# Exponentials of the cumulated sizes made once, the mask moved into the difference product, another loop order

## Chip, cores and metric

The kernel runs on one core of a Trainium2 chip. The metric is the device time of one launch in microseconds; shown is the median of three runs. The core has five engines that run their own instruction streams and wait for each other through semaphores: TensorE (PE, with its weight loads shown apart as PEld), VectorE (DVE), ScalarE (ACT), GpSimd (POOL) and SyncE (SP), which here issues nearly all DMA transfers.

## The reference

The input is `u`, 8 sequences of 1024 tokens with 128 channels. The block is a Mamba-2 layer (a chunked state-space scan) followed by a small mixture of experts, each with layer norms around it:

```python
x = x + _layernorm(_attn_ref(_layernorm(x)))      # the scan
x = x + _layernorm(_ffn_ref(_layernorm(x)))       # 8 experts, top 2, and a shared one

# inside the scan
zxbcdt = u @ in_proj_w                            # z, x, B, C and dt
xBC = _silu(_causal_conv1d(xBC, conv_w, conv_b))  # 4 taps
dt = softplus(dt + dt_bias);  A = -exp(A_log)
A_cum = cumsum(dt * A)                            # inside a chunk
L = exp(A_cum[l] - A_cum[s]) for s <= l, else 0
Y_diag = ((C B^T) * L) (x * dt)
states = decayed sums of B (x * dt)
Y_off = C states * exp(A_cum)                     # what the earlier chunks left
```

`A_cum` is the cumulated size. Two exponentials of it are needed for each pair of token tile and head: `L`, a 128 by 128 matrix with a causal mask, and `exp(A_cum)`, one row of 128 numbers that every partition needs.

## The kernel before, in words

Tokens are handled in 64 tiles of 128, eight (TPS) to a sequence. A tile is one chunk of the scan. The kernel writes out by hand, in four lists, the order in which every engine works; each engine walks through the same list and does only its own part of each step.

- FIRST (up to about 90 us) normalises and turns the whole input, projects sequence 0, and makes all step sizes and cumulated sizes (`sizes` 0 to 4). Step `casts` on POOL makes bf16 copies of constants. SP then fills the constant rows of `csl` and `csr` (L428, L429), and, once DVE has split the cumulated sizes in three bf16 parts, writes these to a DRAM scratch `cs_rows` (L433) and reads them back as rows with `load_rows` (L442, L446).
- STEPS runs seven times, once for each sequence s = 0 to 6. It scans sequence s, projects and convolves sequence s + 1, and finishes the output projection and norm of the sequences before. "Body s" below is one round of it.
- LAST scans sequence 7 and begins the experts; PAIR runs the rest of the experts.

The steps that matter here:

- `exp k` makes both exponentials of tile k. PE fills two PSUM banks with three products of 512 columns: L1260 broadcasts the cumulated sizes to all partitions (`first3` holds three rows of ones), L1261 gives the differences, and L1262 adds the mask to them (identity times `maskb`). ACT turns both banks into `LE[:, k, 0:2, :]` with one exponential of 1024 columns (L570). The next `exp` on PE waits for it (`exp_done`).
- `chunk k`: PE turns x and multiplies B by C (L1269 to L1275); DVE makes `Xdt` (L967) and multiplies it into slot 1 of `LE` (L974); POOL makes `Sd` (L738), multiplies C into slot 0 of `LE` (L766, after `exp_done`), and makes `Xw` (L773).
- `state k`: PE adds up the state (L1282) and the output of the tile (L1291); DVE takes both out (L994 and L1000).
- `job`: one projection of 128 columns (L1309), taken out by ACT (L581, or L585 with a Silu for z); `conv` 0 to 11: the taps on DVE (L986), three to a channel group; `silu`: L589.
- `outproj`, `square`, `sum`, `ms`, `chain`, `newton`, `apply`, `x1`, `back`, `logits`: output projection, norm (statistics and first guess on DVE, Newton steps L814 to L817 on POOL), residual, and router logits (L1346).

Of the kernel before, what the change touches and what calls it, by code (L numbers as in the profile page):

```python
# [5 lines left out]
def ssd_moe_block(nc, dram, out):  # L6
# [34 lines left out]
    WEIGH = 8  # L41

# [3 lines left out]
    with ExitStack() as ctx:  # L46
# [36 lines left out]
        first3 = sb("first3", [P, P], bf16)  # L83
# [41 lines left out]
        tri = le_flat[:, 14 * TN:14 * TN + P]  # L125
        mask_f = le_flat[:, 16 * TN:16 * TN + P]
# [10 lines left out]
        p0_half, p0_a, p0_b, p0_c, p0_y = [le_flat[:, at_p0 + k * NC:at_p0 + (k + 1) * NC] for k in range(5)]  # L137
        fixed = le_flat[:, 23 * TN:23 * TN + (H * P + P) // 2].bitcast(bf16)
# [48 lines left out]

        cs_rows = nc.dram_tensor("cs_rows", (3, NT * H * P), bf16, kind="Internal").ap()
        gd = nc.dram_tensor("gates", (NP, PT * NE, P), f32, kind="Internal").ap()

        names = """started first_consts consts consts_cast zeroed fixed_in rows_out
# [7 lines left out]
        S = {n: sem(n) for n in names}  # L199
        cs_in = [sem(f"cs_in{k}") for k in range(2)]  # L200
# [8 lines left out]
        def wait(eng, name, value):  # L209
# [14 lines left out]
            ('chunk', 1), ('conv', 1), ('state', 0), ('square', 1), ('exp', 4), ('conv', 2), ('sum', 1),  # L224
            ('chunk', 2), ('outproj', 1), ('ms', 1), ('chain', 1), ('exp', 5), ('job', 1), ('conv', 3), ('exp', 6),
            ('newton', 1), ('state', 1), ('conv', 4), ('exp', 7), ('apply', 1), ('conv', 5),
            ('chunk', 3), ('state', 2), ('silu', 0), ('job', 4), ('back', 0), ('state', 3), ('gate', 0), ('job', 2),
            ('chunk', 4), ('exp', 8), ('x1', 1), ('conv', 6), ('outproj', 0), ('square', 0), ('conv', 7),
            ('chunk', 5), ('silu', 1), ('sum', 0), ('conv', 8), ('exp', 9), ('state', 4), ('ms', 0), ('chain', 0),
            ('job', 3),  # L230
            ('chunk', 6), ('conv', 9), ('exp', 10), ('conv', 10), ('logits', 0), ('conv', 11), ('newton', 0),
            ('state', 5), ('silu', 2),
            ('chunk', 7), ('apply', 0), ('job', 5), ('x1', 0), ('state', 6), ('silu', 3), ('back', 1), ('exp', 11),
            ('state', 7), ('logits', 1), ('gate', 1),
# [155 lines left out]
        def _(sp):  # L390
# [56 lines left out]

            load_rows(0, 0)
            load_rows(0, 1)

            def emit(s, par, scan, proj, prev, only=None):
                for what, k in steps(scan, proj, prev, only):
                    if what == "x1":
                        g = (s - k) * 2 + k
                        sp.wait_ge(S["x1_done"], g + 1)
                        sp.dma_start(x_all[:, g * MT:(g + 1) * MT, :], on[:, k, :, :]).then_inc(x1_saved[k], 16)
                    elif what == "chunk" and proj and k in (0, 3):
                        half = min(k, 1)
                        sp.wait_ge(S["de_done"], s * TPS + (half + 1) * TPS // 2)
                        sp.wait_ge(cs_in[half], (s + 1) * 64)  # L460
                        load_rows(s + 1, half)

# [60 lines left out]
        def _(act):  # L523
# [8 lines left out]
            def sizes(k):  # L532
# [9 lines left out]
                if k == 3:  # L542
# [145 lines left out]
        def _(pool):  # L688
# [5 lines left out]
            nc.gpsimd.memset(csl[:, :, :], 0.0).then_inc(S["zeroed"], 1)  # L694
            nc.gpsimd.memset(csr[:, :, :], 0.0).then_inc(S["zeroed"], 1)
            nc.gpsimd.memset(first3[:, :], 0.0).then_inc(S["zeroed"], 1)
            pool.wait_ge(S["zeroed"], 7)

            def casts():
# [4 lines left out]
                nc.gpsimd.tensor_copy(first3[0:3, :], rows_f[0:3, H * P:H * P + P]).then_inc(S["consts_cast"], 1)  # L704
                nc.gpsimd.tensor_copy(identb[:, :], ident[:, :]).then_inc(S["consts_cast"], 1)
                nc.gpsimd.tensor_copy(maskb[:, :], mask_f).then_inc(S["consts_cast"], 1)
# [35 lines left out]
            def emit(s, par, scan, proj, prev, only=None):  # L742
                for what, k in steps(scan, proj, prev, only):
# [14 lines left out]
                    elif what == "chunk":  # L758
                        if 2 <= k < TPS:
                            decay_state(s, k - 1)  # L760
                        if k >= 1:

                            pool.wait_ge(S["exp_done"], T + 1)
# [436 lines left out]
        def _(pe):  # L1200
# [3 lines left out]
            def sizes(k):  # L1204
# [25 lines left out]
            def emit(s, par, scan, proj, prev, only=None):  # L1230
                for what, k in steps(scan, proj, prev, only):
# [18 lines left out]
                    elif what == "exp":  # L1250
# [4 lines left out]
                        if T == 0:  # L1255
# [3 lines left out]
                        wait(pe, "exp_done", T)  # L1259
                        mm(exp_bank[:, 0, :], first3[:, :], csr[:, j, :], start=True, stop=True)  # L1260
                        mm(exp_bank[:, 1, :], csl[:, j, :], csr[:, j, :], start=True, stop=False)  # L1261
                        mm(exp_bank[:, 1, :].rearrange("p (h l) -> p h l", h=H), identb[:, :],  # L1262
                           maskb[:, :].unsqueeze(1).to_broadcast([P, H, P]),
# [199 lines left out]
```

## Time and profile before

| | |
|---|---|
| median of 3 runs | 620.23 us (620.02 to 621.52) |
| the profiled execution, and its span | 621.33 us, 619.1 us |
| PE, PEld, DVE, ACT, POOL busy | 84%, 57%, 72%, 62%, 56% |

The page cuts the span in 40 equal slices. A digit is a share in tenths; PEclk is the clock granted to TensorE, where 9 is near its upper level of 2.4 GHz and 5 its lower level of 1.2 GHz.

```profile
PE   0779357979989889989989989986996899999993
DVE  5681508769879779779779779778775677777655
PEclk9996559989999999999999999997997999999998
DMA  9500000000000000000000000000601667666641
```

The first six slices are FIRST, the next twenty-one the seven bodies, then come LAST and the experts. DMA does next to nothing between the load of the input and the experts.

### The profile page before, as it was taken

How to read it: one execution, taken by the hardware profiler on the slowest of the kernel's cores; microseconds unless marked ns; L12 is line 12 of the kernel's file. 1: busy time of each engine (PE TensorE's matmuls, PEld its weight loads, DVE VectorE, ACT ScalarE, POOL GpSimd, SP SyncE). 2: the span in 40 equal slices, each digit the busy share in tenths (PEclk: the TensorE clock that was granted, in tenths of full speed). 3: DMA queues.
4: the chain of work that ended last, by engine and by line, in shares of the span. 5: the costliest groups of instructions: out<-in, count | busy, mean ns of one | idle time of the engine just before them, and what ended most of it. 6: DMA issues, size and time to landing. Idle time of an engine off the chain costs nothing.

```text
span 619.1 us, 10825 instructions
## 1 busy us (share of the span) xinstructions
PE 521.0 (84%) x3390; PEld 355.8 (57%) x3390; DVE 448.0 (72%) x1311; ACT 385.1 (62%) x609; POOL 347.8 (56%) x799
## 2 busy tenths in 40 slices
PE   0779357979989889989989989986996899999993
PEld 0558114646656656656656656664774577777773
DVE  5681508769879779779779779778775677777655
ACT  0773546765876876876876876884334565565652
POOL 5852004546656656656656656657866355555443
PEclk9996559989999999999999999997997999999998
DMA  9500000000000000000000000000601667666641
GB/s 249 115 2 7 13 6 2 1 20 3 19 20 3 19 19 4 19 20 3 19 20 3 19 20 3 18 19 3 156 18 40 140 154 173 157 146 146 160 109 51
DMA packets 35971, 32.69 MB, mean 53 GB/s; under 512 B 7131, under 2 KB 25356, under 8 KB 35915
## 3 DMA queue, kind: packets, MB, share of 16 engines
q1 hardware_dynamic: 34667, 31.53, 20.4%
q10 hardware_dynamic: 1248, 0.48, 0.3%
q8 instruction: 27, 0.44, 0.3%
q14 instruction: 29, 0.24, 0.1%
HBM read 23.05 MB, written 4.65 MB: 45 GB/s over the span
## 4 chain that ended last, share of the span: by engine, by line
PE 43%; DVE 25%; POOL 11%; ACT 10%; issue 9%; DMA 2%; SPq 1%; POOLq 0%; DVEq 0%; ACTq 0%
DVE xbc L986 10%; PE proj L1309 8%; PE proj L1363 8%; PE sx_bank L1390 5%; PE ys_bank L1291 4%; PE ys_bank L1390 4%; DVE st L887 3%; DVE LE L974 3%; POOL xn_tile L792 2%; ACT LE L570 2%; DVE Xdt L967 2%; ACT L570 2%; PE ys_bank L1282 1%; PE tail_bank L1247 1%; DVE mv L890 1%
## 5 line engine op out<-in xcount | busy, mean ns | idle before, releaser
L986 DVE SCALAR_TENSOR_TENSOR xbc<-proj,cw,xbc 128x1021 f32<-128x1021 f32 (+2 forms) x90 | 115.0, 1278 | 13.3 <-ACT xbc L581 11.9
L1309 PE MATMUL proj<-xT_all,w_in 128*128 128x512 f32 x180 | 93.5, 644 | 15.8 <-DVE xbc L986 15.2
L773 POOL TENSOR_TENSOR Xw<-Xdt,dec_all 128x256 f32<-128x256 f32 x56 | 34.4, 614 | 125.6 <-DVE Xdt L967 125.6
L570 ACT ACTIVATE LE<-exp_bank 128x1024 f32<-128x1024 f32 x64 | 65.6, 1024 | 23.4 <-PE exp_bank L1262 23.2
L644 ACT ACTIVATE exp_bank<-proj,b 128x512 f32<-128x512 f32 x64 | 42.4, 663 | 48.5 <-PE proj L1363 37.3
L766 POOL TENSOR_TENSOR LE<-LE,xbc 128x512 f32<-128x512 f32 x56 | 71.3, 1273 | 0.0
L1363 PE MATMUL proj<-xT_all,w 128*128 128x512 f32 x128 | 64.0, 599 | 1.8 <-ACT exp_bank L644 1.7
L581 ACT ACTIVATE xbc<-proj,cb,cw 128x1024 f32<-128x1024 f32 x30 | 36.2, 1205 | 39.7 <-PE proj L1309 39.7
L1309 PEld LDWEIGHTS proj<-xT_all,w_in 128*128 128x128 f32 x180 | 32.8, 199 | 45.9 <-issue 24.8
L1291 PE MATMUL ys_bank<-LE,Xdt 128*64 128x128 f32 x512 | 52.6, 290 | 0.3 <-DVE gbuf L1000 0.3
L994 DVE TENSOR_TENSOR St<-ys_bank,Sd 128x256 f32<-128x256 f32 x48 | 20.2, 421 | 42.1 <-PE ys_bank L1291 35.9
L967 DVE TENSOR_TENSOR Xdt<-sx_bank,dt_all 128x256 f32<-128x256 f32 x64 | 26.8, 418 | 29.0 <-PE sx_bank L1271 28.1
L1000 DVE SCALAR_TENSOR_TENSOR gbuf<-xbc,dskip,ys_bank 128x128 f32<-128x128 f32 x128 | 38.2, 340 | 9.2 <-PE ys_bank L1291 9.1
L1291 PE MATMUL ys_bank<-LE,St 128*64 128x128 f32 x448 | 44.4, 277 | 0.0
L974 DVE TENSOR_TENSOR LE<-LE,sx_bank 128x512 f32<-128x512 f32 x64 | 43.3, 677 | 0.0
L1291 PEld LDWEIGHTS ys_bank<-LE,Xdt 128*64 128x64 f32 x512 | 29.1, 138 | 22.7 <-issue 17.4
L1282 PE MATMUL ys_bank<-Xw,Btok 128*128 128x256 f32 x112 | 36.3, 406 | 5.0 <-POOL Xw L773 5.0
L1390 PEld LDWEIGHTS sx_bank<-w,LE 128*128 128x128 f32 x240 | 32.0, 201 | 11.1 <-issue 11.1
L1260 PE MATMUL exp_bank<-csr,first 128*128 128x512 bf16 x64 | 25.4, 397 | 12.3 <-ACT LE L570 6.9
L1390 PE MATMUL sx_bank<-w,LE 128*128 128x128 f32 x240 | 34.9, 291 | 0.1
L738 POOL TENSOR_TENSOR Sd<-St,tot_all 128x256 f32<-128x256 f32 x48 | 29.4, 613 | 9.4 <-DVE St L994 6.2
L1390 PEld LDWEIGHTS ys_bank<-w,xbc 128*128 128x128 f32 x224 | 28.8, 192 | 10.1 <-issue 7.4
(210 smaller groups left out, 1297.5 us busy)
## 6 DMA issues: line engine op xcount, KB each, us to landing
zs<-gates SPq DMA_DIRECT2D x16, 512.0 KB, 5.7
LE<-gates SPq DMA_DIRECT2D x16, 512.0 KB, 6.5
x_all<-in_u SPq DMA_DIRECT2D x16, 256.0 KB, 5.7
x_all<-on SPq DMA_DIRECT2D x16, 256.0 KB, 2.3
out_dram<-LE SPq DMA_DIRECT2D x15, 256.0 KB, 2.4
csl<-cs_rows SPq DMA_DIRECT2D x48, 4.0 KB
w<-in_W SPq DMA_DIRECT2D x2, 256.0 KB
w_in<-in_in_proj_w ACTq DMA_DIRECT2D x1, 386.0 KB, 4.2
```

The costliest lines, as they stand in the source:

```text
L570: nc.scalar.activation(LE[:, k % TPS, :, :], exp_bank[:, :, :], ACT.Exp).then_inc(S["exp_done"], 1)
L644: nc.scalar.activation(hbuf[j % 2], src[:, :], ACT.Gelu, bias=b1[:, j:j + 1]).then_inc(S["gelu_done"], 1)
L766: nc.gpsimd.tensor_tensor(e, e, xbc[:, par, NCONV - 1, tile_of(k)].unsqueeze(1) .to_broadcast([P, H, P]), ALU.mult).then_inc(S["ch_done"], 1)
L967: nc.vector.tensor_tensor(Xdt[:, k % 2, :].rearrange("p (h d) -> p h d", h=H), sx_bank[:, P:P + INTER].rearrange("p (h d) -> p h d", h=H), ...
L974: nc.vector.tensor_tensor(m, m, sx_bank[:, 0:P].unsqueeze(1).to_broadcast([P, H, P]), ALU.mult).then_inc(S["m_done"], 1)
L986: nc.vector.scalar_tensor_tensor(y, seq_cols[pair_of(s, JOBS.index(c))][:, 0:SEQ - late], cw[:, c, i:i + 1], y, ALU.mult, ALU.add).then_in ...
L1000: last = nc.vector.scalar_tensor_tensor(gbuf[:, c, tile_of(k)], xbc[:, par, c, tile_of(k)], dskip[:, c:c + 1], ys_bank[:, c * P:(c + 1) * ...
L1282: mm(ys_bank[:, INTER:2 * INTER], Btok[:, k % 2, :], Xw[:, k % 2, :], start=True, stop=True)
L1291: last = mm(ys_bank[a * HD:(a + 1) * HD, c * P:(c + 1) * P], lhs, LE[:, k, 1 - part, h * P:(h + 1) * P], start=(part == 0), stop=(part == ...
L1309: last = mm(seq_pair[pair_of(s, k)][:, m, :], w_in[:, col:col + P], xT_all[:, at:at + MW], start=True, stop=True)
L1363: last = mm(bank[:, :], w1[:, j * P:(j + 1) * P], src, start=True, stop=True)
L1390: mm(o, hg[q][j][:, tile_of(t)], w2[:, j, :], start=(j == 0), stop=False)
```

## The change

- `exp(A_cum)` is made once for all tiles. In `sizes` 4 ACT takes the exponential of the turned cumulated sizes (`e_first`), SP writes it to a new DRAM scratch `e_rows`, and `load_e` broadcasts it to slot 0 of `LE` on all 128 partitions, half a sequence at a time: 0.75 MB for tiles 1 to 3, 1 MB for tiles 4 to 7. The next sequence's half is asked for after `state` 3 and after `state` 7. POOL waits for the transfer (`e_in`), no longer for `exp_done`.
- The broadcast product L1260 is gone. The mask sits in the spare rows 15 to 127 of the difference product: `csl` gets rows of a triangle there, `csr` rows of the mask. Only the first 14 columns of each head still need the product with the identity (4 times 14 columns).
- ACT's exponential covers 512 columns, and two PSUM banks take turns: PE waits for the exponential before the last.
- SP fills the spare rows by nine more transfers, each of 113 rows, behind the nine it had. They need two casts more. PE waits for all eighteen before the first `exp`.
- Three memsets at the start go. STEPS gets another order; LAST and FIRST keep theirs.

```diff
+        e_first = le_flat[:, 15 * TN:16 * TN]
+        trib = le_flat[:, 17 * TN:17 * TN + P // 2].bitcast(bf16)
...
         STEPS = [
             ('job', 0),
             ('chunk', 0), ('conv', 0),
...
+            ('chunk', 1), ('square', 1), ('conv', 1), ('state', 0), ('exp', 4), ('sum', 1), ('conv', 2),
+            ('chunk', 2), ('outproj', 1), ('exp', 5), ('ms', 1), ('job', 1), ('chain', 1), ('conv', 3), ('state', 1),
+            ('exp', 6), ('newton', 1), ('exp', 7), ('conv', 4), ('apply', 1), ('conv', 5), ('exp', 8),
+            ('chunk', 3), ('state', 2), ('silu', 0), ('job', 4), ('state', 3), ('gate', 0), ('job', 2),
+            ('chunk', 4), ('back', 0), ('x1', 1), ('conv', 6), ('square', 0),
+            ('chunk', 5), ('sum', 0), ('exp', 9), ('conv', 7), ('state', 4), ('outproj', 0), ('silu', 1), ('conv', 8),
+            ('ms', 0), ('chain', 0), ('job', 3),
+            ('chunk', 6), ('exp', 10), ('conv', 9), ('conv', 10), ('newton', 0), ('exp', 11), ('logits', 0),
+            ('conv', 11), ('apply', 0), ('state', 5),
+            ('chunk', 7), ('silu', 3), ('job', 5), ('state', 6), ('back', 1), ('x1', 0), ('silu', 2), ('state', 7),
+            ('gate', 1), ('logits', 1),
...
-            sp.wait_ge(S["consts_cast"], 1)
+            sp.wait_ge(S["consts_cast"], 3)
             for j in range(TPS):
                 sp.dma_start(csr[3:3 + 3 * H, j, :], fixed[3:3 + 3 * H, 0:H * P]).then_inc(S["fixed_in"], 16)
...
+            sp.dma_start(csl[NSIZE:P, :, :], trib[NSIZE:P, :].unsqueeze(1).to_broadcast([P - NSIZE, TPS, P])
+                         ).then_inc(S["fixed_in"], 16)
+            for j in range(TPS):
+                sp.dma_start(csr[NSIZE:P, j, :].rearrange("p (h l) -> p h l", h=H),
+                             maskb[NSIZE:P, :].unsqueeze(1).to_broadcast([P - NSIZE, H, P])).then_inc(S["fixed_in"], 16)
             sp.wait_ge(S["pre_dve"], 17)
...
+            sp.wait_ge(S["pre_exp"], 6)
+            sp.dma_start(e_rows[0, :].rearrange("(a r l) -> r a l", a=2, l=P),
+                         e_first.rearrange("p (a l) -> p a l", a=2)).then_inc(S["e_out"], 16)
             sp.wait_ge(S["rows_out"], 48)
+            sp.wait_ge(S["e_out"], 16)
...
+            def load_e(s, half):
+
+                HT = TPS // 2
+                lo = 1 - half
+                at = (s * TPS + half * HT + lo) * (H * P)
+                src = e_rows[:, at:at + (HT - lo) * H * P].rearrange("o (t n) -> o t n", n=H * P)
+                sp.dma_start(LE[:, half * HT + lo:(half + 1) * HT, 0, :], src.to_broadcast([P, HT - lo, H * P])
+                             ).then_inc(e_in[half], 16)
...
+                if k == 4:
+                    act.wait_ge(S["pre_dve"], 14)
+                    nc.scalar.activation(e_first, tail_bank[:, 0:TN], ACT.Exp).then_inc(S["pre_exp"], 1)
...
-                        nc.scalar.activation(LE[:, k % TPS, :, :], exp_bank[:, :, :], ACT.Exp).then_inc(S["exp_done"], 1)
+                        nc.scalar.activation(LE[:, k % TPS, 1, :], exp_bank[:, k % 2, :], ACT.Exp).then_inc(S["exp_done"], 1)
...
-                    pe.wait_ge(S["fixed_in"], 16 * (TPS + 1))
+                    pe.wait_ge(S["fixed_in"], 32 * (TPS + 1))
...
-                        wait(pe, "exp_done", T)
-                        mm(exp_bank[:, 0, :], first3[:, :], csr[:, j, :], start=True, stop=True)
...
+                        wait(pe, "exp_done", T - 1)
+                        mm(exp_bank[:, k % 2, :], csl[:, j, :], csr[:, j, :], start=True, stop=False)
+                        mm(exp_bank[:, k % 2, :].rearrange("p (h l) -> p h l", h=H)[:, :, 0:NSIZE - 1], identb[:, :],
+                           maskb[:, 0:NSIZE - 1].unsqueeze(1).to_broadcast([P, H, NSIZE - 1]),
                            start=False, stop=True).then_inc(S["de_done"], 1)
```

`NSIZE` is 3 + 3 H = 15, so `P - NSIZE` is 113.

## Rows read from the trace of the kernel before

**Rows 1.** Busy time by engine in one stretch, body 4; columns in its first line.

```profile
core 0: us, PE busy (x) PEld busy (x) DVE busy (x) ACT busy (x) POOL busy (x), PEclk, DMA share, GB/s
...
272.00:318.40 46.40, 41.67 (x297) 27.70 (x295) 37.99 (x99) 34.43 (x49) 29.97 (x59) 1.00 0.04 13
```

**Rows 2.** Timeline of body 4: start, length (us), engine, line, [idle before <-releaser].

```profile
295.49 0.67 PE L1282 MATMUL ys_bank<-Xw,Btok 128*128 128x256 f32 x2 [0.73 <-POOL Xw L773]
...
310.51 3.91 DVE L986 SCALAR_TENSOR_TENSOR xbc<-proj,cw,xbc 128x1021 f32<-128x1021 f32 x3
...
314.47 1.98 PE L1309 MATMUL proj<-xT_all,w_in 128*128 128x512 f32 x4 [1.05 <-DVE xbc L986]
...
318.30 0.59 DVE L1000 SCALAR_TENSOR_TENSOR gbuf<-xbc,dskip,ys_bank 128x128 f32<-128x128 f32 x2
...
318.77 0.38 PE L1262 MATMUL exp_bank<-maskb,identb 128*128 128x512 bf16 x1
...
319.08 0.20 PEld L1291 LDWEIGHTS ys_bank<-LE,Xdt 128*64 128x64 f32 x4 [0.42 <-DVE gbuf L1000]
```

**Rows 3.** Groups of instructions, whole span: count, busy us, mean ns, idle before.

```profile
L570 ACT ACTIVATE LE<-exp_bank 128x1024 f32<-128x1024 f32 x64 | 65.6, 1024 | 23.4 <-PE exp_bank L1262 23.2
...
L570 ACT ACT_TABLE_LOAD x22 | 28.2, 1283 | 0.4
...
L615 ACT ACTIVATE xT_all<-tail_bank 128x512 f32<-128x512 f32 x16 | 9.5, 593 | 7.7 <-PE tail_bank L1339 7.3
```

**Rows 4.** Timeline of body 0, DVE and PE.

```profile
122.79 0.16 DVE L1031 TENSOR_TENSOR veps<-msb,mv 128x4 f32<-128x4 f32 x1 [1.17 <-ACT msb L601]
...
128.50 2.39 PE L1309 MATMUL proj<-xT_all,w_in 128*128 128x512 f32 x4 [2.55 <-DVE xbc L986]
```

**Rows 5.** Timeline of the beginning of LAST, ACT and DVE.

```profile
414.82 0.51 ACT L625 ACTIVATE scored<-logits 128x384 f32<-128x384 f32 x1
...
415.60 0.40 DVE L1048 TENSOR_SCALAR scored<-scored 128x384 f32<-128x384 f32 x1
```

**Rows 6.** Timeline of the end of FIRST: POOL, SP, ACT and PE.

```profile
47.72 0.71 POOL L703 CAST LE<-LE 15x640 bf16<-15x640 f32 x1
...
48.62 0.28 POOL L705 CAST identb<-ident 128x128 bf16<-128x128 f32 x1
...
48.45 6.11 SPq L428 DMA_DIRECT2D csr<-LE  x8
54.61 0.79 SPq L429 DMA_DIRECT2D csl<-LE  x1
74.74 1.44 SPq L433 DMA_DIRECT2D cs_rows<-LE  x3
77.45 0.26 SPq L442 DMA_DIRECT2D csr<-cs_rows  x1
...
76.70 2.94 ACT L589 ACTIVATE xbc<-xbc 128x1024 f32<-128x1024 f32 x3
...
80.36 0.58 PE L1260 MATMUL exp_bank<-csr,first 128*128 128x512 bf16 x1 [4.61 <-DMA csl<-cs_rows]
...
89.32 3.42 PE L1309 MATMUL proj<-xT_all,w_in 128*128 128x512 f32 x4
```

**Rows 7.** SP's DMA queue in five stretches: packets, MB, share of 16 engines.

```profile
q1 hardware_dynamic: 27, 0.01, 3.4%
...
q1 hardware_dynamic: 66, 0.02, 2.7%
...
q1 hardware_dynamic: 219, 0.10, 4.5%
...
q1 hardware_dynamic: 816, 0.20, 57.9%
...
q1 hardware_dynamic: 203, 0.00, 5.9%
```

**Rows 8.** DMA issues of the experts' gates, broadcast in 2 KB rows: size, time to landing.

```profile
LE<-gates SPq DMA_DIRECT2D x16, 512.0 KB, 6.5
```

More of the change, by code:

```diff
@@ L41, in ssd_moe_block @@
     WEIGH = 8
+    NSIZE = 3 + 3 * H
     u_v = dram["u"].rearrange("s (t p) d -> p (s t) d", p=P)
@@ L185, in second_in @@
             return [sx_bank, ys_bank][(g + 1) % 2] if g else proj_bank[1]
+        e_rows = nc.dram_tensor("e_rows", (1, NT * H * P), f32, kind="Internal").ap()
         cs_rows = nc.dram_tensor("cs_rows", (3, NT * H * P), bf16, kind="Internal").ap()
         gd = nc.dram_tensor("gates", (NP, PT * NE, P), f32, kind="Internal").ap()
-        names = """started first_consts consts consts_cast zeroed fixed_in rows_out
+        names = """started first_consts consts consts_cast zeroed fixed_in rows_out e_out
             p0_chain p0_newton p0_tr p0_evac p0_dt pre_exp pre_dve pre_pe
@@ L199, in ssd_moe_block @@
         S = {n: sem(n) for n in names}
+        e_in = [sem(f"e_in{k}") for k in range(2)]
         cs_in = [sem(f"cs_in{k}") for k in range(2)]
@@ L223, in ssd_moe_block @@
             ('chunk', 0), ('conv', 0),
[L224 to L234, printed above, removed]
+            ('chunk', 1), ('square', 1), ('conv', 1), ('state', 0), ('exp', 4), ('sum', 1), ('conv', 2),
[9 more added lines that the diff above has]
+            ('gate', 1), ('logits', 1),
         ]
@@ L446, in load_rows @@
                     sp.dma_start(csl[3 + H * k:3 + H * k + H, to, :], src).then_inc(cs_in[half], 16)
+            def load_e(s, half):
[5 more added lines that the diff above has]
+                             ).then_inc(e_in[half], 16)
             load_rows(0, 0)
             load_rows(0, 1)
+            sp.wait_ge(S["p0_tr"], NM)
+            sp.wait_ge(S["consts_cast"], 6)
+            sp.wait_ge(S["fixed_in"], 32 * (TPS + 1))
+            load_e(0, 0)
+            load_e(0, 1)
             def emit(s, par, scan, proj, prev, only=None):
@@ L461, in emit @@
                         load_rows(s + 1, half)
+                    elif what == "state" and proj and k % (TPS // 2) == TPS // 2 - 1:
+                        half = k // (TPS // 2)
+                        sp.wait_ge(S["c_done"], s * TPS + k + 1)
+                        sp.wait_ge(e_in[half], (s + 1) * 16)
+                        load_e(s + 1, half)
             def of_pair(i):
@@ L693, in _ @@
             nc.gpsimd.memset(hs[:, :, :], 0.0).then_inc(S["zeroed"], 1)
[L694 to L697, printed above, removed]
+            pool.wait_ge(S["zeroed"], 4)
             def casts():
@@ L703, in casts @@
                 nc.gpsimd.tensor_copy(fixed[0:3 + 3 * H, :], rows_f[0:3 + 3 * H, :]).then_inc(S["consts_cast"], 1)
[L704 removed]
+                nc.gpsimd.tensor_copy(trib, tri).then_inc(S["consts_cast"], 1)
+                nc.gpsimd.tensor_copy(maskb[:, :], mask_f).then_inc(S["consts_cast"], 1)
                 nc.gpsimd.tensor_copy(identb[:, :], ident[:, :]).then_inc(S["consts_cast"], 1)
[L706 removed]
                 for c in range(2):
@@ L761, in emit @@
                         if k >= 1:
-                            pool.wait_ge(S["exp_done"], T + 1)
+                            half = k // (TPS // 2)
+                            if k == 1 or k == TPS // 2:
+                                pool.wait_ge(e_in[half], (s + 1) * 16)
                             pool.wait_ge(S["xbc_ready"], (s + 1) * NCONV)
@@ L1258, in emit @@
                             wait(pe, "z_done", max([c - NCONV + 1 for c in odd if c >= NCONV], default=0))
-                        wait(pe, "exp_done", T)
-                        mm(exp_bank[:, 0, :], first3[:, :], csr[:, j, :], start=True, stop=True)
-                        mm(exp_bank[:, 1, :], csl[:, j, :], csr[:, j, :], start=True, stop=False)
-                        mm(exp_bank[:, 1, :].rearrange("p (h l) -> p h l", h=H), identb[:, :],
-                           maskb[:, :].unsqueeze(1).to_broadcast([P, H, P]),
+                        wait(pe, "exp_done", T - 1)
+                        mm(exp_bank[:, k % 2, :], csl[:, j, :], csr[:, j, :], start=True, stop=False)
+                        mm(exp_bank[:, k % 2, :].rearrange("p (h l) -> p h l", h=H)[:, :, 0:NSIZE - 1], identb[:, :],
+                           maskb[:, 0:NSIZE - 1].unsqueeze(1).to_broadcast([P, H, NSIZE - 1]),
                            start=False, stop=True).then_inc(S["de_done"], 1)
```

1 line of the change is left out of this document (removed).

## Prediction

> **What bounds the kernel now.** I read four views in this order. First the page's slices: the bodies are uniform, with no DMA, and the start runs at TensorE's lower clock. Then one body by engine: in 46.4 us PE is busy 41.7, DVE 38.0, ACT 34.4 and POOL 30.0 [rows 1]. All four are near their limit and none is at it, so the shares don't tell what a saved product is worth. So third the chain of waits through one body, with the timeline beside it. In body 4 it runs so. DVE works without a gap from `chunk 0` to the statistics of `chain 1`; POOL's Newton steps, its norm and its part of `chunk 3` follow; PE waits for that `Xw` before `state 3` (295.49) [rows 2]. From there DVE works again without a gap to the end of `conv 11`, whose three taps take 3.91 us (310.51) [rows 2], and PE has waited for these when it starts job 5 (314.47) [rows 2]. Then come `state 6`, `state 7`, `logits`, and job 0 of the next body. Last I read the end of FIRST and SP's queue, since the change puts its new work there.
>
> **The change part by part: the bodies.** An `exp` loses its first product and most of its third. One 512-column product takes a slot of about 0.22 us, so PE is spared about 0.3 us per `exp`, 2.6 us a body. ACT's exponential falls from 1024 to 512 columns, 1.024 to about 0.593 us [rows 3], 3.4 us a body. I followed the new list against the old times to see what is late next.
> - From `chunk 0` to `state 3` DVE and POOL have the same steps in the same order, so PE and ACT only wait longer for them: nothing.
> - `exp 8` now sits ahead of `silu 0` on ACT, and job 2 waits for the z that follows. ACT starts `apply 1` 16.6 us after job 0; 1.4 for it, 0.6 for `exp 8`, 0.3 for the copy, 1.28 for the table, then about 1.0 for the Silu and 0.9 for z end at 22.1. `state 3` ends at 22.4, so this is just hidden; were POOL 0.3 faster it would be the bound.
> - From `state 3` to `conv 11` DVE has the same work, with `conv 7` and `chunk 5`, `conv 8` and `state 4` exchanged: nothing.
> - After `conv 11` the list drops `exp 11` from between `back 1` and `state 7`. The chain of waits passes through its products, and one would book their 0.65 us as gain. But its last product was issued at 318.77 and DVE's part of `state 6` ended at 318.89; PE took up `state 7` at 319.08, waiting for DVE [rows 2]. The gain is 0.1 at most. ACT has now a table load, two Silus and z there, and `back 1` behind the first of them: done 45.1 us after job 0, when `logits 1` wants it at 45.4. Covered by 0.3.
> - Table loads: three to Exp and three to Silu a body in both lists. SP is moved past nothing that PE needs soon; its rows for `exp 8` come some 7 us behind the 1 MB of `load_e` and are wanted after 13.
> - The broadcast itself: 0.5 MB in such rows landed in 6.5 us with as much behind it [rows 8], so I allow 13 us for 1 MB. Asked for after `state 7`, it is wanted in `chunk 4`, some 25 us later.
> So a body gains 0 to 0.1 us; I take 0.05 for six of them, 0.3. **Body 0** differs: with no earlier sequence DVE reaches its norm sooner and waits 1.17 us for ACT [rows 4], which came late from two table loads and a 1.02 us exponential. In the new list `square 0` goes first and the exponential is halved; DVE then comes later than ACT: minus 1.2. PE stood 2.55 us before job 5 and its next matmuls took 2.39 us at a falling clock, where body 4 has 1.98 [rows 2, 4]. It will now stand about 2.0; I leave that as it is.
>
> **LAST** gets a wait: `exp 11` had left the Exp table in place, now the Silu of `silu 2` is last. The router's exponential, which started at 414.82 [rows 5], must load its table first (1.283 [rows 3]): it ends at 414.82 + 1.28 + 0.51 = 416.6. DVE took it up at 415.60, without a pause behind `chunk 0`; all that POOL and DVE do next hangs on it: plus 1.05.
>
> **The start, without the fills.** SP now waits for `e_rows` before `load_rows`. ACT's three Silus ran from 76.70 to 79.64 [rows 6]; the exponential comes behind the second, at 78.66, loads its table (1.28) and takes about 0.4: 80.35. The third of SP's row transfers took 1.75 us from issue to SP's next step (75.70 to 77.45 [rows 6]), so `load_rows` starts at 82.1 instead of 77.45, and PE's first `exp` at 85.0 instead of 80.36. Before, four `exp` took until 89.32 [rows 6], each waiting for the one ahead; with two banks and half an exponential each they take about 2.7. Job 0 starts at 87.7: minus 1.6. The removed memsets lay under DVE's first statistics: nothing.
> Sum so far: -0.3 - 1.2 + 1.05 - 1.6 = -2.05 us.
>
> **The fills.** The nine new transfers have 113 rows each: 113 x 8 packets of 256 bytes for `csl`, 8 x 113 x 4 for `csr`, 4520 in all. Spread over 16 engines they would be 5 us of work under SP's own issue time (18 x 0.76 us, from 49 to 62.8 [rows 6]), long before the rows of 74.74. The queue's counts say how transfers were spread [rows 7]. First row, 56 to 57 us: `csl`, 3 rows by 8, has 24 packets of data, and 27 are counted. Second, 88 to 92: 3 rows, and three times 4 rows by 4; 51 of data, 66 counted. Third, 48 to 57: eight times 12 rows, and the 3-row one; 120 and 219. Fourth, 75.6 to 77.1: three times 256, and 816. The surplus is 3, 3 + 3 x 4, 8 x 12 + 3 and 3 x 16: one more for each engine that took part. The engines were 3, 4, 12 and 16 for 3, 4, 12 and 128 leading rows, always with equal shares. The number 113 is prime: an equal share exists for one engine alone. That one engine can carry a whole transfer is in the fifth row, 24.8 to 26.4: 203 tiny packets at 5.9% of sixteen engines, 0.94 of one. I take it that all 4520 go through one engine.
> The Trainium skill (DMA: Bandwidth & Descriptors, "Why a DMA increments its semaphore by 16 and not by 1") has this as a rule: the engines are the largest count up to 16 that divides the leading sizes, and 127 partitions give one. The counts above agree for 3, 4, 12 and 128; no row shows a prime above 16. By the opposite rule, as many as there are rows, the sum would stop at -2.05.
> Price of a packet [rows 7]: 0.579 x 16 x 1.5 us / 816 = 17.0 ns (256 bytes, sixteen engines full); 0.034 x 16 x 1 / 27 = 20.1 (256 bytes, three engines, SBUF to SBUF); 0.027 x 16 x 4 / 66 = 26 (mixed, nearly idle); 0.059 x 16 x 1.6 / 203 = 7.4 (a few bytes). A long stream of 256 bytes on a full engine is nearest to the first: 17.0.
> The same skill page ("Why small descriptors are slow (HBM only)") has 11 cycles for a 256-byte descriptor, at the fabric's 850 MHz 13 ns; by that estimate the forecast would be 653. The full engines of the trace stand above it.
> The time: two casts more put SP's start at 48.95, behind eight transfers and one (6.11 + 0.79 [rows 6]) the first fill is issued at 55.9 to 56.7 and flows from 57.3, as the first `csl` transfer, issued by 55.4, has its packets after 56.0. 4520 x 17.0 ns = 76.8 us: until 134.1. PE waits for all 18 before `exp 8`, and SP's row transfers, a sixteenth of each on that engine, stand behind the fills: 0.9 more, 135.0. `load_rows` then starts at 135.1 instead of 82.1: **plus 53.0**. Nothing covers it, since every engine has run out of FIRST by then.
> Sum: -2.05 + 53.0 = +51 us. The profiled execution took 621.33 us with 2.2 around its span of 619.1, and lies 1.1 above the median; added to the median, 620.2 + 51 = **671**.
>
> **The rivals.**
> - A, the fills spread over many engines: the steps above without them, 618.2. For it: 113 rows can be shared unevenly. Against: no count shows an uneven share.
> - B, the fills spread, and the removed work of PE is on the path after all: 0.65 us a body and 1.0 more in ACT's middle stretch, 7 x 1.65 less, 607; half of it, 613. Against it is DVE's unbroken work.
> - C, the fills spread, and TensorE's clock falls in each body, since PE does 2.6 us less and stands up to 1.3 us ahead of `state 3`, where `back 0` filled part of the time. Its price is body 0's: job 5 and `state 6` took 1.7 us longer: 6 x 1.7, 628. Against: body 4 stands 1.05 and 0.73 us at the upper clock throughout [rows 1, 2].
> - D, the broadcast lands later than 25 us after its issue: then POOL's part of `chunk 4` waits in each body, 5 us for each 5 us of lateness, 650 and more. The 6.5 us speak against it.
>
> **How the numbers follow.** One engine, 671: 0.80. Its price per packet sets its range: 11 ns (between 7.4 and 17, nearer to the middle) gives 645, 24 ns (near the 26) gives 705. These bounds hold nearly all of that case and with it the 8 in 10, so the range stops there. A: 0.13, of which 0.08 under 618.4. B: 0.03. C: 0.03. D: 0.01. A change of 0.3%, 1.9 us, is about what a measurement of this kernel can tell from none. Faster: 0.08 + 0.03, rounded to 0.11; same: 0.05; slower: 0.84.
>
> **What would show it.** After: DMA share at 0.06 from 57 to 134 us, hardly any engine busy from 80 on, the first `exp` at 138 waiting for the fills, then bodies 46.3 us long. If the stretch is there with another length, the price per packet was wrong. If the share is high for 5 us and gone, it is A. If bodies differ from 46.3 by more than 0.2, my walk through the list missed a wait; if LAST doesn't show DVE waiting 1.05 us for L625, the table was there.

## The result, and the profile after

The changed kernel takes 658.25 us (median of 6 runs, 656.82 to 662.59), the kernel before 620.41 us (6 runs, 619.56 to 623.40): ratio 1.0615, 95% interval 1.0574 to 1.0656. The forecast was 671 with a range from 645 to 705. The profiled execution of the changed kernel took 656.82 us with a span of 655.0 us, 35.9 us more than before. Its page, in the same 40 slices:

```profile
PE   0887300378788978888888898887897899999994
DVE  6662400088679778877977987797678477777755
PEclk9986655599899999999999999998799699999997
DMA  9400000301201210210112012012240646666551
```

In slices six and seven, 82 to 115 us, neither PE nor DVE does anything to speak of. SP's queue from the first fill on (start, length, line):

```profile
55.98 0.68 SPq L435 DMA_DIRECT2D csl<-LE  x1
56.70 56.95 SPq L438 DMA_DIRECT2D csr<-maskb  x8
113.69 7.36 SPq L442 DMA_DIRECT2D cs_rows<-LE  x3
121.10 0.47 SPq L445 DMA_DIRECT2D e_rows<-LE  x1
123.11 0.27 SPq L455 DMA_DIRECT2D csr<-cs_rows  x1
```

SP issues the fills from 55.98 on, and `load_rows` starts at 123.11 where it started at 77.45 [rows 6]. The issue itself stands: the chain of waits (start, length, what) has nearly the same piece for each fill from the third on, and one more before the second row transfer:

```profile
56.70 12.28 SPq L438
...
69.03 6.25 SPq L438
...
107.37 6.28 SPq L438
...
113.69 6.34 SPq L442
```

PE waits for what comes behind (its waits from 60 to 130 us; total, times, longest), and then starts job 0:

```profile
PE exp_bank L1294 <- DMA csl<-cs_rows: 50.5, 1, 50.5
```

```profile
128.08 2.46 PE L1342 MATMUL proj<-xT_all,w_in 128*128 128x512 f32 x4
```

Between 70 and 80 us the queue's count (packets, MB, share of 16 engines) is

```profile
q1 hardware_dynamic: 709, 0.18, 8.0%
```

That is 10 us / 709 = 14.1 ns from one packet to the next. The share says 0.080 x 16 = 1.28 engines, more than one, so the records of packets on the one engine overlap: one lasts 0.080 x 16 x 10 us / 709 = 18.1 ns, but the next begins before it ends.

**Where the 35.9 us come from**, by the starts of PE's work in both traces:

| stretch | before | after | difference |
|---|---|---|---|
| start to job 0 of body 0 | 89.32 | 128.08 | +38.76 |
| body 0 | 46.32 | 44.31 | -2.01 |
| bodies 1 to 6 | 278.05 | 275.11 | -2.94, 0.49 each |
| LAST to the end | 205.4 | 207.5 | +2.1 |

Body 4, in a stretch as in [rows 1], and its timeline as in [rows 2]:

```profile
310.20:356.00 45.80, 39.15 (x287) 26.36 (x288) 37.64 (x98) 30.85 (x48) 29.86 (x58) 1.00 0.15 54
```

```profile
330.85 0.67 PE L1315 MATMUL ys_bank<-Xw,Btok 128*128 128x256 f32 x2 [1.16 <-POOL Xw L807]
...
345.48 3.91 DVE L1020 SCALAR_TENSOR_TENSOR xbc<-proj,cw,xbc 128x1021 f32<-128x1021 f32 x3
...
349.44 1.98 PE L1342 MATMUL proj<-xT_all,w_in 128*128 128x512 f32 x4 [0.77 <-DVE xbc L1020]
...
353.92 0.44 PE L1324 MATMUL ys_bank<-LE,Xdt 128*64 128x128 f32 x4 [0.45 <-DVE gbuf L1034]
```

PE is 2.5 us less busy and ACT 3.6 us, and the body, from one job 0 to the next, is 0.5 us shorter. By the starts in the chain of waits, job 0 to `state 3` takes 20.65 us (before 20.67), `state 3` to `conv 11` 14.63 (before 15.02), `conv 11` to job 5 3.96 (before 3.96), job 5 to the next job 0 6.57 (before 6.69). The 0.39 in the middle is new to me; the 0.12 at the end, where PE now waits 0.45 us for DVE in place of working on `exp 11`, is the "0.1 at most" of the forecast. In LAST ACT loads its table, and DVE waits:

```profile
448.59 1.28 ACT L660 ACT_TABLE_LOAD   x1
449.88 0.52 ACT L660 ACTIVATE scored<-logits 128x384 f32<-128x384 f32 x1
...
450.44 0.36 DVE L1082 TENSOR_SCALAR scored<-scored 128x384 f32<-128x384 f32 x1 [0.94 <-ACT scored L660]
```

### The profile page after: what moved, and what is told of

It is laid out like the page before. It is cut to its first block, busy times and chain, and to the rows that moved or that the text cites. A ratio compares the mean times of both kernels' runs of the same rounds, so it can differ in the third digit from the quotient of the medians.

```text
span 655.0 us, 10699 instructions
## 1 busy us (share of the span) xinstructions
PE 501.0 (76%) x3326; PEld 349.4 (53%) x3326; DVE 446.2 (68%) x1311; ACT 360.4 (55%) x612; POOL 342.9 (52%) x796
## 4 chain that ended last, share of the span: by engine, by line
PE 35%; DVE 30%; POOL 12%; SPq 11%; issue 7%; ACT 2%; DMA 1%; POOLq 0%; DVEq 0%; ACTq 0%
DVE xbc L1020 12%; SPq L438 9%; PE proj L1342 7%; PE proj L1396 7%; PE sx_bank L1423 5%; DVE st L921 4%; PE ys_bank L1423 4%; PE ys_bank L1324 4%; DVE LE L1008 3%; DVE Xdt L1001 2%; POOL xn_tile L826 2%; DVE gbuf L1034 2%; DVE mv L924 2%; PE ys_bank L1315 1%; POOL LE L800 1%
## 5 line engine op out<-in xcount | busy, mean ns | idle before, releaser
L605 ACT ACTIVATE LE<-exp_bank 128x512 f32<-128x512 f32 x64 | 36.4, 596 | 55.8 <-PE exp_bank L1295 55.4
L1294 PE MATMUL exp_bank<-csr,csl 128*128 128x512 bf16 x64 | 23.0, 394 | 54.4 <-DMA csl<-cs_rows 50.5
L1315 PE MATMUL ys_bank<-Xw,Btok 128*128 128x256 f32 x112 | 37.6, 418 | 9.7 <-POOL Xw L807 7.0
L1294 PEld LDWEIGHTS exp_bank<-csr,csl 128*128 128x128 bf16 x64 | 6.3, 98 | 62.5 <-issue 59.6
L644 ACT ACTIVATE on<-tail_bank,shift,rst 128x128 f32<-128x128 f32 x64 | 24.1, 456 | 26.5 <-POOL shift L820 26.5
```

The source lines that it names most:

```text
L1315: mm(ys_bank[:, INTER:2 * INTER], Btok[:, k % 2, :], Xw[:, k % 2, :], start=True, stop=True)
```

## Experiments

The theory: 113 rows can be cut in equal shares for one DMA engine only, so 4520 packets follow one another there, and all else of the change is worth a few us. The rivals: the packets or SP's issuing are slow whatever the rows; the loop order or the broadcast have a part in it. Lines of "SP's queue" and "counts" below are the views shown above.

**The same fills, cut in 112 rows and 1.**

`N16` is 127, and takes the place of `P` in the nine transfers; two follow for row 127:

```diff
+            N16 = NSIZE + (P - NSIZE) // 16 * 16
+            sp.dma_start(csl[NSIZE:N16, :, :], trib[NSIZE:N16, :].unsqueeze(1).to_broadcast([N16 - NSIZE, TPS, P])
...
+            sp.dma_start(csl[N16:P, :, :], trib[N16:P, :].unsqueeze(1).to_broadcast([P - N16, TPS, P])
+                         ).then_inc(S["fixed_in"], 16)
+            sp.dma_start(csr[N16:P, :, :].rearrange("p j (h l) -> p (j h) l", h=H),
+                         maskb[N16:P, :].unsqueeze(1).to_broadcast([P - N16, TPS * H, P])).then_inc(S["fixed_in"], 16)
```

> The changed kernel with the same bytes filled, but the 113 rows cut in 112 and 1: nine transfers of 112 rows and two of one row, eleven in place of nine. Theory (equal shares, so 113 rows lie on one DMA engine): 112 rows can lie on 16 engines, 7 rows each; the two of one row have 8 and 32 packets. The fills are done under SP's own issue time, before the rows of about 75 us; SP's first load_rows starts at about 82.1 instead of 123.1 us, and the time is 658.25 - 41.0 = 617.2 (616 to 618.5), 0.5% under the kernel before. In the page the DMA share is well over 0.1 for a few us from 56 on, and not 0.08 up to 120. Rival (the 4520 small packets themselves, or the way SP issues them, take the 63 us, whatever the rows): still 657 to 660.

Measured: 616.92 us (615.27 to 618.43), ratio to before 0.9935 (95% interval 0.9909 to 0.9961, as in all that follow). SP's queue, and the count from 59 to 60 us:

```profile
58.01 5.53 SPq L439 DMA_DIRECT2D csr<-maskb  x8
...
82.73 0.26 SPq L460 DMA_DIRECT2D csr<-cs_rows  x1
```

```profile
q1 hardware_dynamic: 775, 0.19, 97.3%
```

One row taken out of each transfer gives back 41.3 us, and the kernel is then 0.65% faster than before. The eight fills are issued in 5.5 us. Note the price with sixteen engines full (share 97.3%): 16 x 1 us / 775 = 20.6 ns from packet to packet on each, where the lone engine took 14.1.

**A cut at 106 and 7.** The same edit with `N16 = NSIZE + 106`.

> As the run before, but the cut is at 106 and 7 rows. 106 is 2 x 53. Theory (the engines are the largest number up to 16 that divides the rows): two engines carry the large transfers, 106 x 40 = 4240 packets at 14 ns over 2 are 29.7 us, then 280 packets over 7 engines, 0.6: the fills end at about 87.6 instead of 120 us. load_rows starts 3.1 later, as in the changed kernel, at 90.7: 617.2 + 8.6 = 626 (624 to 628). SP stands about 3 us at each of the large transfers in place of 6.3. Rival (only a count with no divisor at all falls to one engine, others are spread unevenly): as with 112 and 1, 617. Rival (packets, not engines): 658.

Measured: 626.00 us in one run, as forecast. SP's queue, and the count from 60 to 80 us:

```profile
56.76 26.48 SPq L439 DMA_DIRECT2D csr<-maskb  x8
```

```profile
q1 hardware_dynamic: 2841, 0.72, 15.9%
```

Twice the pace: 7.04 ns from packet to packet, 14.1 on each of two engines; SP stands 2.9 to 3.0 us at each. It is the divisor that counts, not primes as such.

**The kernel before with nine such transfers.** They write zeros over rows that hold zeros, and PE waits for them too.

```diff
+            R = 3 + 3 * H
+            sp.dma_start(csl[R:P, :, :], first3[R:P, :].unsqueeze(1).to_broadcast([P - R, TPS, P])
+                         ).then_inc(S["fixed_in"], 16)
+            for j in range(TPS):
+                sp.dma_start(csr[R:P, j, :].rearrange("p (h l) -> p h l", h=H),
+                             first3[R:P, :].unsqueeze(1).to_broadcast([P - R, H, P])).then_inc(S["fixed_in"], 16)
```

> The kernel before with nine transfers of 113 rows alone: zeros from rows 15 to 127 of first3 to the same rows of csl and csr, which hold zeros already, in the place where the changed kernel fills; PE waits for them too. All else is the kernel before. Theory: 4520 packets of 256 bytes on one engine at 14.0 ns are 63.2 us, from 56.9 to 120.1 us; the cs_rows and load_rows follow, load_rows at about 122.3 instead of 77.45: plus 44.9, so 665 (662 to 668). Rival (the fills are slow in the changed kernel for another reason, such as the broadcast or the new wait for e_rows): 620 to 626.

Measured: 666.11 us in one run, 45.7 over the kernel before. SP's queue stands exactly as in the changed kernel:

```profile
56.14 56.95 SPq L435 DMA_DIRECT2D csr<-first  x8
```

So the transfers do it alone. The packets of the whole span count the engines. Of the kernel before, this one, the changed kernel, and the cuts at 112 and at 106:

```profile
q1 hardware_dynamic: 34667, 31.53, 20.4%
```

```profile
q1 hardware_dynamic: 39196, 32.69, 19.7%
```

```profile
q1 hardware_dynamic: 46892, 47.50, 26.5%
```

```profile
q1 hardware_dynamic: 47051, 47.50, 28.0%
```

```profile
q1 hardware_dynamic: 46915, 47.50, 27.5%
```

The nine transfers add 4529 to the kernel before: 4520 of data and 9 more, one for each engine of each transfer, so one engine each. The cut at 106 has 23 more than the changed kernel: 9 x 2 + 2 x 7 - 9. The cut at 112 has 159 more: 9 x 16 - 9 = 135, and 24 for its two transfers of one row; 8 + 16 would be these spread over their 8 and 32 packets, a split that I infer from the count alone. The Trainium skill (DMA: Bandwidth & Descriptors, "Why a DMA increments its semaphore by 16 and not by 1") takes the slowest dimension that isn't of size 1, which for one row is just the next one; the differences between these five counts agree with it.

**Packets of 1 KB on the one engine.** The price of a packet was the term that I mis-sized; does it go by packet or by byte?

```diff
+                for h in range(H):
+                    nc.gpsimd.tensor_copy(mask4[:, h * P:(h + 1) * P], mask_f)
...
-                sp.dma_start(csr[NSIZE:P, j, :].rearrange("p (h l) -> p h l", h=H),
-                             maskb[NSIZE:P, :].unsqueeze(1).to_broadcast([P - NSIZE, H, P])).then_inc(S["fixed_in"], 16)
+                sp.dma_start(csr[NSIZE:P, j, :], mask4[NSIZE:P, :]).then_inc(S["fixed_in"], 16)
```

> The changed kernel with the eight fills of csr read from a new tile of four masks side by side (three more copies of it on POOL beside the first and one, about 1.1 us), so that a packet has 1 KB in place of 256 bytes: 904 of 1 KB and 904 of 256 bytes. Same rows, so one engine by the theory. It asks what the term that I mis-sized depends on. If a packet costs 14 ns whatever its size: fills end at 58.1 + 25.3 = 83.4, time 658.25 - 36.6 = 622. If a byte costs as much as in the 256-byte ones (18.3 bytes per ns): no change but POOL's 1.1, 659. My estimate: 256-byte packets take 12.7 us, those of 1 KB run at 25.6 bytes per ns (410 GB/s over 16 engines was reached in the changed kernel's broadcast), 36 us: fills end at 107, time 646 (643 to 650).

Measured: 650.09 us in one run, just above the forecast of 643 to 650. Count from 75 to 100 us:

```profile
q1 hardware_dynamic: 582, 0.59, 6.8%
```

A packet of 1 KB takes 25 us / 582 = 43 ns, 24 bytes per ns, one of 256 bytes 14.1 ns, 18 bytes per ns: with the larger packets a byte costs a quarter less time. An estimate from these two prices, taken as a fixed part and a part by the byte: 4.5 ns for each packet, and 37.6 ns for each KB. So it goes by both, mostly by the byte. (This run casts the mask five times, four more than the change.)

**The rest of the change, with the old list.** The cut at 112, and `STEPS` of the kernel before.

> The changed kernel with the fills of 112 and 1 rows (the first run) and the loop order STEPS of the kernel before. It asks where the 0.5 us a body come from that I had forecast as 0.05 (period 46.34 before, 45.82 to 45.86 after). My reading of the two traces: 0.16 us are DVE's wait for the copy msb, which stood on ACT behind a 1.02 us exponential; 0.2 are that two conv steps followed each other without a step between them in the old list; 0.12 are exp 11's products. With the old list the exponential is still half as long and exp 11 has one product, so period 46.34 - 0.16 - 0.12 = 46.06 (46.0 to 46.12). LAST finds the Exp table in place (1.0 less), body 0 has the old order (about 1 more): 616.9 + 6 x 0.2 - 1.0 + 1.0 = 618 (617 to 619.5). Rival (all of the gain comes from the shorter exponential and the products): 45.85. Rival (all comes from the list): 46.34.

Measured: 623.03 us (620.86 to 627.91), ratio 1.0047 (1.0021 to 1.0074), 5 us over the forecast. Bodies 1 to 5, columns as in [rows 1]:

```profile
131.80:180.20 48.40, 41.39 (x282) 28.31 (x288) 38.69 (x100) 31.19 (x47) 30.00 (x58) 0.93 0.15 51
180.20:226.40 46.20, 38.41 (x282) 26.43 (x288) 37.70 (x98) 31.31 (x49) 30.01 (x58) 1.00 0.15 53
226.40:273.70 47.30, 39.86 (x282) 27.12 (x287) 37.74 (x98) 31.32 (x48) 30.01 (x58) 0.96 0.16 52
273.70:320.50 46.80, 39.59 (x282) 27.09 (x288) 37.73 (x98) 31.37 (x49) 29.99 (x58) 0.96 0.15 53
320.50:366.50 46.00, 38.20 (x283) 26.40 (x288) 37.77 (x98) 31.30 (x49) 30.00 (x58) 1.00 0.15 54
```

At the full clock a body takes 46.0 to 46.2, as the reading of the 0.5 us wanted. But in the others the granted clock falls. That is rival C, which I had given 0.03, not in the new list but in the old one. Ahead of the fall in body 3 PE stood 1.5 us for the squares of `sum 0`, where it had stood 0.4 in the kernel before with its full products. But it stood 1.51 us at 211.20 in body 2 as well, whose clock stayed up, so this wait alone doesn't decide it. Body 3 of this run, then body 4 of the kernel before:

```profile
257.20 1.05 PE L1366 MATMUL bt_bank<-ones,sq 128*128 128x1 f32 x8 [1.52 <-POOL sq L819]
```

```profile
305.60 1.05 PE L1328 MATMUL bt_bank<-ones,sq 128*128 128x1 f32 x8 [0.41 <-POOL sq L780]
```

**The kernel before with the new list alone.**

> The kernel before with the loop order STEPS of the changed kernel and nothing else. Theory: copy msb now stands ahead of exp 10, no conv follows another but 9 and 10, exp 11 is away from state 7: each of the three gains comes from the list too, 46.34 - 0.16 - 0.2 - 0.12 = 45.86. Rival: exp 8 ahead of silu 0 with the exponential of 1.02 us makes z late for job 2 by 0.43 - 0.3 = 0.1, period 46.0. LAST waits 1.0 for the Exp table as in the changed kernel. Time 620.4 - 6 x 0.45 + 1.0 - 1.0 (body 0) = 617.7 (616.5 to 619.5).

Measured: 657.04 us (655.30 to 658.77), ratio 1.0595 (1.0556 to 1.0634), 39 us over the forecast. A body takes 51.5 us. PE's waits in one:

```profile
PE exp_bank L1260 <- ACT LE L570: 4.9, 3, 2.6
```

The new list puts `exp 7` and `exp 8`, and `exp 10` and `exp 11`, close together. With one exponential in flight PE stands 1.1, 1.2 and 2.6 us ahead of them; the last one alone has a copy and a table load of ACT in it. I had looked for late steps on ACT and forgotten PE's own wait for `exp_done`.

**One exponential at a time.** It splits the 5.2 us a body (51.5 against 46.34): the cut at 112 with

```diff
-                        wait(pe, "exp_done", T - 1)
+                        wait(pe, "exp_done", T)
```

> The changed kernel with the spread fills (112 and 1 rows), in which PE's exp waits for the exponential just ahead of it, as before the change, and not for the one before that; the two banks are so used one at a time. It splits the 5.2 us a body that the new list cost in the kernel before (period 51.5 with the new list alone, 45.86 with all of the change) into the two banks and the rest (half the exponential, one product in place of three). Theory: in that run PE stood 1.1, 1.2 and 2.6 us ahead of exp 7, exp 8 and exp 11. Here each exponential is 0.43 and each set of products 0.4 shorter: about 0.5, 0.5 and 1.9 remain. What stands ahead of exp 7 and 8 is covered by PE's 1.2 us for POOL before state 3; the 1.9 us are partly covered by the 0.8 before job 5: period about 47.0 (46.5 to 48.5), time 616.9 + 6 x 1.1 = 623.5 (621 to 632). Rival (the banks are what counts, the sizes don't): period near 51, time near 650. Rival (with the short exponential the banks are not needed): 617.

Measured: 639.93 us (638.16 to 643.18), ratio 1.0314 (1.0282 to 1.0347), where I had forecast 623.5 with a range up to 632. Bodies take 48.4 to 48.6 us and, where the clock falls, 50.1. PE's waits in one of the latter:

```profile
PE exp_bank L1299 <- ACT LE L610: 4.0, 3, 2.6
```

The wait ahead of `exp 11` is still 2.6, and so it is in a body at the full clock: the table load is in it whatever the size of the exponential, which I had not held apart. So in the new list the second bank is worth 639.93 - 616.92 = 23.0 us of the kernel; all else that changed beside the list is worth 657.04 - 639.93 = 17.1.

**More work for PE in the old list.** The run with the old list, and ahead of each real product

```diff
+                        for _ in range(2):
+                            mm(exp_bank[:, k % 2, :], csl[:, j, :], csr[:, j, :], start=True, stop=True)
```

> The run with spread fills and the old list, with two more products of 512 columns ahead of each exp, written to the same bank and overwritten by the real one: PE has again nearly the work of the kernel before. In the run without them TensorE's granted clock fell to 0.7 and under in five of the seven bodies, after PE had stood 1.5 us for the squares before sum 0, and bodies took 46.0 to 48.4 us. Theory (the product work that the change removes had kept the clock up in the old list; my rival C): the clock stays at its upper level through all bodies and each takes 46.0 to 46.3, time 623.0 - 6 = 617 (616 to 619), so more work on PE makes this kernel faster. Rival (the falls come from something else): bodies as long as without them or longer, 623 to 626.

Measured: 618.39 us (616.35 to 618.92), ratio 0.9956 (0.9939 to 0.9972): 4.6 us faster than without the idle products. The clock is 1.00 in all of bodies 1 to 6, where it had fallen in four of them. The third and fourth of the stretches above are now

```profile
224.70:270.80 46.10, 41.84 (x303) 27.96 (x303) 37.74 (x98) 31.27 (x48) 29.91 (x58) 1.00 0.16 53
270.80:316.90 46.10, 41.84 (x303) 27.97 (x303) 37.75 (x98) 31.27 (x48) 29.89 (x58) 1.00 0.15 53
```

**A version faster than both.** The cut at 112, and three small things:

```diff
-        e_first = le_flat[:, 15 * TN:16 * TN]
+        e_first = le_flat[:, 24 * TN + P // 2:25 * TN + P // 2]
...
-            ('job', 5), ('silu', 2), ('silu', 0), ('sizes', 4), ('silu', 3), ('exp', 8), ('exp', 9), ('exp', 10),
+            ('job', 5), ('silu', 2), ('silu', 0), ('silu', 3), ('sizes', 4), ('exp', 8), ('exp', 9), ('exp', 10),
...
-            sp.wait_ge(S["e_out"], 16)
...
             load_rows(0, 1)
+            sp.wait_ge(S["pre_exp"], 6)
+            sp.dma_start(e_rows[0, :].rearrange("(a r l) -> r a l", a=2, l=P),
+                         e_first.rearrange("p (a l) -> p a l", a=2)).then_inc(S["e_out"], 16)
+            sp.wait_ge(S["e_out"], 16)
...
+                        if k == 2 and s == NSEQ - 2:
+                            nc.scalar.activation(warm[:, :], three_halves[:, 0:1], ACT.Exp)
```

> A version meant to be faster than both: the changed kernel with the fills of 112 and 1 rows; e_first lies where exp 8 to 11 don't write, its exponential comes behind the three Silus, and SP sends e_rows out behind load_rows in place of ahead of it, so PE's first exp no longer waits for it; and a one-column exponential behind silu 2 of the last round of STEPS fetches the Exp table ahead of LAST. Theory: load_rows at 77.9 as before instead of 82.7; ACT's Silus end at 79.9, table and e_first until 81.6, four exps two by two, job 0 at 83.2 instead of 87.9: 4.7 less. DVE in LAST waits 0.2 instead of 0.95 for L665's exponential. 616.9 - 4.7 - 0.7 = 611.5 (610.5 to 613.5), 1.4% under the kernel before. Rival: e_rows leaves at 81.7, load_e at 83.6 lands at 87.6 to 88, and POOL's part of chunk 1 of sequence 0, due at about 87.2, waits for it: up to 1 us given back, 612.5.

Measured: 610.30 us (609.83 to 611.29), ratio 0.9835 (0.9811 to 0.9858), 0.2 us below the range of the forecast. PE starts job 0 at 81.22 us and DVE's wait in LAST is 0.47. POOL does wait for the first broadcast:

```profile
POOL LE L808 <- DMA LE<-e_rows: 1.1, 1, 1.1
```

From LAST on this version still took 208.6 us, where the kernel before took 205.4. A stretch of each there, the 14 us of this version and the 8 us of the kernel before in which TensorE is near its lower clock:

```profile
409.55:423.55 14.00, 10.44 (x55) 7.64 (x56) 8.29 (x40) 4.34 (x10) 11.37 (x25) 0.54 0.02 4
```

```profile
425.70:433.70 8.00, 5.39 (x36) 3.94 (x36) 5.43 (x29) 3.95 (x9) 5.44 (x20) 0.58 0.02 4
```

**Idle products in LAST.** Two runs with 4 and 8 of them ahead of each of its four `exp`:

```diff
+                        for _ in range(4 if s == NSEQ - 1 else 0):
+                            mm(exp_bank[:, k % 2, :], csl[:, j, :], csr[:, j, :], start=True, stop=True)
```

> The fast version (rows first, table early) with four idle products of 512 columns ahead of each of the four exps of LAST, into the bank that the exp is about to overwrite, 16 in all, 3.5 us of PE's time at the upper clock. What it asks: the spans of the changed kernel and of its variants are 2 to 4 us longer from the beginning of LAST on than in the kernel before, of which the table load explains 1.0. In the fast version TensorE's granted clock falls 11 us into LAST, when PE has stood idle for three quarters of 4 us, and stays at 0.5 for 13 us; in the kernel before, whose exps put in three whole products each, it falls at 13 us and stays down for 7. Theory (the removed product work is missing here as it was in the old list): with the idle products the stretch at 0.5 is again about 7 us or less and the time is 610.3 - 2 to 3 = 607.8 (606.5 to 609). Rival (the low stretch is covered by DVE and POOL, or the products only delay the exps): 610 to 612.

> The same with eight idle products ahead of each exp of LAST, 32 in all, 7 us of PE's time. Theory: clock as well kept or better; but each exp is 1.8 us later than without, and chunk 1 with its route work waits on PE: 607 to 610, no better than with four. Rival (they only delay): 612 to 614.

Measured: 609.76 us (608.73 to 609.90), ratio 0.9819 (0.9799 to 0.9838), and 611.20 us (610.96 to 611.92), ratio 0.9845 (0.9825 to 0.9865). I had forecast 607.8 for four and 607 to 610 for eight; both medians lie above. The clock did as expected: with four it is low for 3 to 4 us, with eight it stays up through this part. The time did not follow clearly: four give 0.5 us and eight cost 0.9 by the medians, both inside the intervals. In the profiled executions the part from LAST on took 206.9 us with four and 207.7 with eight, against 208.6 without, but what lies ahead of it, where these kernels are the same, was longer by 0.5 and 1.9 us. So what the low clock costs here, if anything, is not shown. Whatever makes this part longer than the 205.4 us of the kernel before lies ahead of the first product with an expert's `w` and `LE`: that product starts 63.3 us behind the start of LAST in the kernel before, 65.2 in the changed one and 66.2 in this version, and from there on the three differ by 0.3 us. The table load explains 1.0 of it in the changed kernel; the rest stays open.

## Why the prediction was right, and where it was not

- **The fills on one engine: right**, and with them the sign and the size. Shown by the kernel before with the nine transfers alone, by the cuts at 112 and 106 rows, and by the counts.
- **The price of a packet: the term that was mis-sized.** "A long stream of 256 bytes on a full engine is nearest to the first: 17.0." It took 14.1 ns, so 63.7 us in place of 76.8; with that one number the sum is 671 - 13.1 = 657.9. That this is so near the measured 658.25 is in part luck: the profiled executions lie only 35.9 us apart where this sum has 37.9, since body 0 and the bodies gained 3.5 us more than forecast, LAST cost 1.0 more and the start 0.5 more. Two errors lay in the price. Share times engines over count gives how long a packet's record lasts (18.1 ns here), not the time to the next one; on the lone engine the two differ, since records overlap. And the row came from sixteen engines at once, which I called full at a share of 57.9%; at 97.3%, in the cut at 112, a packet followed every 20.6 ns. The share of 0.08 and not 0.06 shows the overlap too. A slip in the range: 24 ns gives 671 + 31.6 = 703 and not 705. And the start does not all run at the lower clock, as the prediction has it: in the first three slices the granted clock is at its upper level. Nothing rests on that.
- The Trainium skill (DMA: Bandwidth & Descriptors, "Why small descriptors are slow (HBM only)") gave an estimate of 13 ns and 653 us; the lone engine's 14.1 ns lie nearer to it than to my row. The same section of the Trainium skill has a fixed overhead of about 3 cycles for each packet, and says that transfers between SBUF tiles don't suffer from it. These fills go from SBUF to SBUF, and the two prices above leave 4.5 ns for each packet, so the measurement speaks for the overhead here too.
- **Where the time shows: right.** PE's first `exp` waited for the rows, at 125.80 in place of 138. Not foreseen: SP stands at each issue. It cost nothing here, since the rows had to go behind the fills anyway.
- **The start without the fills: nearly right.** `load_rows` at 82.73 (82.1 forecast), PE's job 0 at 87.75 (87.7), in the run cut at 112.
- **The bodies: 0.05 forecast, 0.49 measured.** "From `state 3` to `conv 11` DVE has the same work", taken at nothing, missed a wait. Before, ACT's copy `msb` stood behind a whole exponential, and DVE took it up 0.16 us late:

```profile
308.56 0.18 ACT msb L601
308.76 0.17 DVE veps L1031
```

  In the new list it comes ahead of `exp 10` and is there at 342.2, long before DVE wants it at 343.74. Half of the other 0.2 us lies in two convs that followed each other before: DVE was 2.51 us behind their start at its next step, where the same two, each followed by another step, now take 1.19 and 1.20. With the old list and the short exponential a body took 46.0 to 46.2, between the 45.8 and the 46.3, so list and exponential each have a part.
- **Body 0: -1.2 forecast, -2.0 measured** (-3.5 in the run cut at 112). The direction was right; in that run the clock stayed up at job 5, where it fell in the kernel before and in the changed one, which I had left as it was.
- **LAST: +1.05 forecast**, 1.03 measured: DVE takes up the exponential that waited for its table 2.94 us behind the start of LAST, before 1.91. The other 1.1 us up to the end were not foreseen.
- **Rivals.** A, fills spread, is what the cut at 112 makes: 616.9, forecast 618.2. B fell short: of the 0.65 us ahead of `state 7` the body gained 0.12. C is real for the clock, but in the old list and in LAST; its price in the old list is the 4.6 us of the idle products. D did not show: the broadcasts landed in 5 and 4 us.

## What to carry to other kernels

Look at the row count of each DMA between SBUF tiles: a row more or less (113 in place of 112) can put a whole transfer on one engine, and everything behind it in the queue waits. Spare resources and loop order belong together: put into the kernel before, the new list costs 5.2 us a body; put on top of the smaller exponential and the second bank, it takes the kernel from 623.0 to 616.9 us. After work is taken off TensorE, look at the granted clock behind its waits, and judge by the time: keeping it up gave 4.6 us in the bodies and nothing clear in LAST.

## What the runs showed of the hardware

- A transfer of 113 rows ran on one DMA engine, one of 106 rows on two, of 112 on sixteen, SBUF to SBUF.
- On a lone engine, packets of 256 bytes follow each other every 14.1 ns (18 bytes per ns), on each of two engines 14.1, on each of sixteen 20.6; packets of 1 KB on a lone engine every 43 ns (24 bytes per ns). By estimate from the two sizes a packet has a fixed cost of 4.5 ns.
- SP is held at the issue while a lone engine works off its transfers: 6.3 us for each transfer of 452 packets, 3.0 with two engines, 4.8 to 5.1 for 113 packets of 1 KB once the queue was filled. It runs about one transfer ahead: the last fill was issued at 113.65 us, and 4520 packets at 14.1 ns from about 57 end 6 to 7 us later (an estimate).
- Work taken off PE in the old list (2.6 us a body) let its granted clock fall in four of bodies 1 to 6 (to a mean of 0.93 to 0.96, before 1.00 in all), and idle products put it back to 1.00 and brought 4.6 us. In body 0 it was below 1.00 before as well (0.93).
